# Attention with sixteen heads of 16: an earlier start of the score maxima and shared partitions for the last keys

**Profile.** The page is one execution under the profiler, slowest core; times in us unless marked ns, Lnnn a source line. Parts: engine busy times, 40 slices in busy tenths (PEclk is TensorE's granted clock), DMA queues, the critical chain, the costliest instruction groups (busy, mean ns, idle before and its releaser), DMA issues. The chain is left out here.

```text
span 1320.3 us, 23200 instructions
## 1 busy us (share of the span) xinstructions
PE 1162.5 (88%) x8748; PEld 770.7 (58%) x8752; DVE 1001.3 (76%) x1874; ACT 861.7 (65%) x1303; POOL 315.0 (24%) x348
## 2 busy tenths in 40 slices
PE   7999999858774888799899999887997999999997
PEld 3677677534221444467466666645883666666654
DVE  6888788296767885394888999766986998998654
ACT  5877778474443888332677777655885777777553
POOL 3000000100352000000153645501660356265100
PEclk8999999959995998989899999999999999999989
DMA  7999989102474000721699999624645999998600
GB/s 275 182 187 186 192 167 178 64 0 74 94 134 74 2 3 2 164 101 49 112 198 189 203 180 173 106 96 147 185 132 123 173 182 187 177 168 158 121 1 8
DMA packets 450835, 170.02 MB, mean 129 GB/s; under 512 B 437161, under 2 KB 437545, under 8 KB 449065
## 3 DMA queue, kind: packets, MB, share of 16 engines
q1 hardware_dynamic: 450736, 168.72, 61.7%
HBM read 58.84 MB, written 0.26 MB: 45 GB/s over the span
## 5 line engine op out<-in xcount | busy, mean ns | idle before, releaser
L462 PE MATMUL ps<-ctxT,L_xattn_qk 128*128 128x512 f16 x1152 | 269.5, 384 | 0.8 <-DVE L_xattn_mx L742 0.5
L766 DVE SCALAR_TENSOR_TENSOR arena<-L_xattn_sm,L_xattn_rr,arena 128x1024 f16<-128x1024 f32 x192 | 261.1, 1400 | 9.4 <-ACT arena L612 9.4
L597 ACT ACTIVATE L_xattn_sm<-L_xattn_sm,L_xattn_mx 128x2048 f32<-128x2048 f32 x96 | 192.3, 2003 | 73.5 <-DVE L_xattn_mx L742 72.0
L612 ACT ACTIVATE arena<-L_xattn_sm,L_xattn_rr 128x1024 f16<-128x1024 f32 x192 | 210.0, 1141 | 5.2
L462 PEld LDWEIGHTS ps<-ctxT,L_xattn_qk 128*128 128x128 f16 x1152 | 112.3, 99 | 129.5 <-issue 9.0
L484 PE MATMUL ps<-arena,ctx 128*128 128x256 f16 x1488 | 177.6, 273 | 0.0
L484 PEld LDWEIGHTS ps<-arena,ctx 128*128 128x128 f16 x1488 | 145.4, 98 | 31.8
L742 DVE CUSTOM_DVE_ANT_0 L_xattn_sm<-ps,L_xattn_bias 128x1024 f32<-128x1024 f32 x96 | 117.0, 1219 | 53.3 <-issue 53.2
L742 DVE CUSTOM_DVE_ANT_0 L_xattn_sm<-ps,L_xattn_bias,L_xattn_mx 128x1024 f32<-128x1024 f32 x96 | 123.2, 1284 | 2.1 <-DVE L_xattn_mx L742 1.5
L475 PE MATMUL ps<-arena,ctx 128*128 128x128 f16 x1488 | 100.1, 221 | 9.8 <-DMA arena<-arena 9.6
L475 PEld LDWEIGHTS ps<-arena,ctx 128*128 128x128 f16 x1488 | 91.7, 99 | 25.0 <-DMA arena<-arena 13.3
(11 more groups left out here) (585 smaller groups left out, 2114.0 us busy)
## 6 DMA issues: line engine op xcount, KB each, us to landing
L_ffn_ring<-in_L_ffn_experts SPq DMA_DIRECT2D x34, 384.0 KB, 3.6
arena<-in_L_xattn_w SPq DMA_DIRECT2D x36, 320.0 KB, 3.8
arena<-in_L_ffn_experts SPq DMA_DIRECT2D x8, 768.0 KB, 8.9
arena<-in_L_xattn_w SPq DMA_DIRECT2D x6, 640.0 KB, 7.5
arena<-arena SPq DMA_TRANSPOSE x193, 4.5
arena<-in_L_ffn_codes SPq DMA_DIRECT2D x1, 3072.0 KB, 11.8
arena<-in_L_attn_w SPq DMA_DIRECT2D x1, 2163.0 KB, 19.5
arena<-in_L_attn_w SPq DMA_DIRECT2D x2, 1026.0 KB, 5.1
```

Of the source, the lines that this page charges most:

```text
L462: last = nc.tensor.matmul(ps[:, at, :], qk[:, h // 2, qp, h % 2, b * P:(b + 1) * P], k.ctxT[:, cp, b, at * 512:(at + 1) * 512], start=(a = ...
L597: nc.scalar.activation(sm[:, u % 2, :], sm[:, u % 2, :], ACT.Exp, bias=mx[:, u % 2, 1:2], scale=-1.0, accum_out=rs[:, u % 2:u % 2 + 1]).th ...
L612: nc.scalar.mul(pp[:, u % 2, 0, at], sm[:, u % 2, at], rr[:, u % 2:u % 2 + 1]).then_inc(s.p_high, 1)
L766: nc.vector.scalar_tensor_tensor(pp[:, u % 2, 1, at], sm[:, u % 2, at], rr[:, u % 2:u % 2 + 1], pp[:, u % 2, 0, at], ALU.mult, ALU.subtrac ...
```

**Timings so far.**

| what | value |
|---|---|
| time, median of 3 | 1318.96 us (1318.61 to 1323.48) |
| profiled execution | 1322.07 us, its span 1320.3 us |
| mean granted TensorE clock, share of full | 0.947 |
| busy over the span | PE 1162.5 us (88%), DVE 1001.3 us (76%), ACT 861.7 us (65%), POOL 315.0 us (24%) |
| maxima of scores, L2780 | 128 times, mean 686 ns |
| softmax exponentials of the loop, L2605 | 128 times, mean 684 to 685 ns |

**Reference program.**

```python
y_dca = y[:, -DCA:, :]                      # the last 16 context rows of each batch
y_main = y[:, :-DCA, :]
kv_dca = (y_dca @ Wkv_dca + bkv_dca).reshape(b, DCA, 2, H, HD)
k_dca = _ln(kv_dca[:, :, 0], kn_dca_w, kn_dca_b)
v_dca = kv_dca[:, :, 1]
q = _ln((x @ Wq + bq).reshape(b, s1, H, HD), qn_w, qn_b)
kv = jnp.concatenate([y_main @ Wk + bk, y_main @ Wv + bv], axis=-1).reshape(b, s2, H, 2 * HD)
k = _ln(kv[..., :HD], kn_w, kn_b)
v = kv[..., HD:]
ctx = softmax(q k^T * SCALE) v              # _attn, per head
ctx_dca = softmax(q k_dca^T * SCALE) v_dca
return (ctx + ctx_dca) @ Wo + bo
```

**Change tried.** From group 11 on (`EARLY`) TensorE issues three score tiles per group, ahead of the products of the group two later; VectorE takes their maxima, 15 by the end of the groups and five after. A score matmul now waits for its own bank or for its pair's. The last keys of both batches stand on 32 partitions of one tile instead of 16 partitions of two; their normalisation, transposes and scores are made at earlier groups. Squares for the query and last-key variance go to ScalarE. In groups 2 and later the `beside` work stands between the variance and the scaling. The last keys' exponential comes after all groups, their division after the maxima, and their transpose and product stand in steps 1 and 2 of the loop, with two ScalarE copies.

```diff
...
+EARLY = 11
...
-        kvd = late[0:LAST, 1536:2560].rearrange("p (b j h d) -> p b j h d", b=B, j=2, h=NH)
+        kvd = late[0:B * LAST, 1536:2048].rearrange("p (j h d) -> p j h d", j=2, h=NH)
...
-                    if gi == 10:
+                    if gi == 7:
...
+                nc.gpsimd.tensor_copy(ctx_end[:], k.ctxT[:, :, :, CTX - LAST:])
...
+                for b in range(B):
+                    last = nc.gpsimd.tensor_copy(sel[:, b, :].rearrange("p (h y) -> p h y", h=8),
+                                                 k.ident[0:B * LAST, b * LAST:(b + 1) * LAST]
+                                                 .rearrange("p (a y) -> p a y", a=1).broadcast_to([B * LAST, 8, LAST]))
...
-                    if gi == 8:
+                    if gi == 6:
...
+            def s_task(task):
+                quarter, pair, which = task // 4, task // 2 % 2, task % 2
+                G, at = quarter // 4, quarter % 4
+                return G, at, pair, which, S_BANK[task % 3]
...
+                def scores(first, end):
+                    for task in range(first, end):
+                        G, at, pair, which, bank = s_task(task)
+                        b, a = G // 4, 2 * (G % 4) + pair
+                        ahead = task + 1 if which == 0 and task + 1 < end else task
+                        if ahead >= 3:
+                            pe.wait_ge(s.s_read, ahead - 2)
                         nc.tensor.matmul(ps[:, bank, :], qs[half(which), b, a, :],
                                          ks[b][half(which), 4 * at:4 * at + 4, a, :],
                                          start=True, stop=True).then_inc(s.s_ready, 1)
@@ -2353,6 +2361,8 @@
                     pe.wait_ge(s.m_ready, G + 1)
                     if G >= 2:
                         pe.wait_ge(s.o_ready, G - 1)
+                    if G == 1:
+                        pe.wait_ge(s.do_ready, 1)
                     if G == 5:
                         pe.wait_ge(s.oT_ready, 1)
...
-                    if gi == 8:
-                        pe.wait_ge(s.d_added, 1)
-                    if gi < 12:
-                        keep_busy(k, 5 if gi < 3 else 4 if gi < 8 else 6, 3)
-                    if gi + 2 < GROUPS:
-                        products(gi + 2)
-                        offsets(gi + 2)
-                    if gi == 0:
-                        xT_tensor(k, pe, k.xn, 4, n)
+                    if gi == EARLY:
+                        pe.wait_ge(s.q_turned, 16)
+                        for p in range(2):
+                            pe.wait_ge(turned[p], 16 * GROUPS // 4)
+                    if gi >= EARLY:
+                        scores(3 * (gi - EARLY), 3 * (gi - EARLY) + 3)
+                    else:
+                        keep_busy(k, 6, 3)
                     if gi == 1:
...
+                    if gi + 2 < GROUPS:
+                        products(gi + 2)
+                        offsets(gi + 2)
+                    if gi == 0:
+                        xT_tensor(k, pe, k.xn, 4, n)
                     if gi == 2:
                         pe.wait_ge(s.w_low, 2)
+                        pe.wait_ge(s.set, 2)
+                        for a, (cp, wpart) in enumerate(PARTS):
+                            last = nc.tensor.matmul(ps[0:B * LAST, 5, :], ctx_end[:, cp, :, :].rearrange("p b y -> p (b y)"),
+                                                    wdp[:, wpart, :], start=(a == 0), stop=(a == len(PARTS) - 1))
+                        last.then_inc(s.d_psum, 1)
+                    if gi == 6:
+                        pe.wait_ge(s.dn_ready, 1)
+                        for c in range(DC):
+                            last = nc.tensor.transpose(ps[:, 5, c * B * LAST:(c + 1) * B * LAST],
+                                                       kvd[:, 0, 8 * c:8 * c + 8, :].rearrange("p h d -> p (h d)"),
+                                                       k.ident[0:B * LAST, 0:B * LAST])
+                        last.then_inc(s.dT_psum, 1)
+                        pe.wait_ge(s.set, 4)
...
+                            last = nc.tensor.matmul(ps[:, 7, b * D:(b + 1) * D], sel[:, b, :],
+                                                    kvd[:, 1, :, :].rearrange("p h d -> p (h d)"), start=True, stop=True)
+                        last.then_inc(s.vrep_psum, 1)
...
-                    if gi == 10:
...
-                    if gi == 12:
+                    if gi == 9:
...
-                    if gi == 12:
-                        pe.wait_ge(s.q_turned, 16)
-                        for p in range(2):
-                            pe.wait_ge(turned[p], 16 * GROUPS // 4)
-                    if gi >= 12:
-                        scores(gi - 12, 0)
-                        scores(gi - 12, 1)
-                pe.wait_ge(s.dp_ready, 1)
-                for at in range(B * DC):
-                    last = nc.tensor.transpose(ps[:, 7, at * P:(at + 1) * P],
-                                               pd[:, 8 * at:8 * at + 8, :].rearrange("p h y -> p (h y)"), k.ident[:])
-                last.then_inc(s.dpT_psum, 1)
-                pe.wait_ge(s.dpT_ready, 1)
-                for b in range(B):
-                    for c in range(DC):
-                        last = nc.tensor.matmul(ps[:, 7, b * D + c * P:b * D + (c + 1) * P], pdT[:, b, c, :],
-                                                vdb[:, b, c, :, :].rearrange("p h d -> p (h d)"), start=True, stop=True)
-                last.then_inc(s.do_psum, 1)
-                scores(4, 0)
-                pe.wait_ge(s.do_ready, 1)
...
+                def turn_last():
+                    pe.wait_ge(s.dp_ready, 1)
+                    for at in range(B * DC):
+                        last = nc.tensor.transpose(ps[:, 3, at * P:(at + 1) * P],
+                                                   pd[:, 8 * at:8 * at + 8, :].rearrange("p h y -> p (h y)"), k.ident[:])
+                    last.then_inc(s.dpT_psum, 1)
+                def mix_last():
+                    pe.wait_ge(s.dpT_ready, 1)
+                    for b in range(B):
+                        for c in range(DC):
+                            last = nc.tensor.matmul(ps[:, 3, b * D + c * P:b * D + (c + 1) * P], pdT[:, b, c, :],
+                                                    vdb[:, b, c, :, :].rearrange("p h d -> p (h d)"), start=True, stop=True)
+                    last.then_inc(s.do_psum, 1)
+                scores(15, 18)
+                pe.wait_ge(s.dcent, 1)
                 maxima_turned(0)
-                scores(4, 1)
+                scores(18, 20)
                 for p in range(2):
                     pe.wait_ge(turned[p], 16 * GROUPS // 2)
                 pe.wait_ge(s.kn_ready, GROUPS)
...
-                        scores(step + AHEAD, 0)
+                        scores(4 * (step + AHEAD), 4 * (step + AHEAD) + 2)
+                    if step == 1:
+                        turn_last()
+                    if step == 2:
...
+                    if gi == 2:
+                        act.wait_ge(s.q_centred, 1)
+                        nc.scalar.activation(qsq, q.rearrange("p b h d -> p (b h) d"), ACT.Square, bias=k.zero[:])\
+                            .then_inc(s.q_squared, 1)
+                    if gi == 3:
+                        act.wait_ge(s.qvar, 1)
+                        nc.scalar.activation(qst[:, 1, :], qst[:, 1, :], ACT.Sqrt, bias=eps[:, 1:2], scale=1.0 / HW)\
+                            .then_inc(s.qstd, 1)
+                        act.wait_ge(s.d_centred, 1)
+                        nc.scalar.activation(dsq, kvd[:, 0, :, :], ACT.Square, bias=k.zero[0:B * LAST, :])\
+                            .then_inc(s.d_squared, 1)
                     if gi == 4:
-                        act.wait_ge(s.qvar, 1)
-                        nc.scalar.activation(qst[:, 1, :], qst[:, 1, :], ACT.Sqrt, bias=k.zero[:]).then_inc(s.qstd, 1)
-                    if gi == 7:
+                        act.wait_ge(s.dvar, 1)
+                        nc.scalar.activation(dst[:, 1, :], dst[:, 1, :], ACT.Sqrt, bias=eps[0:B * LAST, 1:2], scale=1.0 / HW)\
+                            .then_inc(s.dstd, 1)
+                    if gi == 6:
                         act.wait_ge(s.q2_ready, 1)
                         act.wait_ge(s.set, 3)
...
+                    if gi == 7:
+                        act.wait_ge(s.dT_psum, 1)
+                        nc.scalar.activation(kdT[:].rearrange("p c b y -> p (c b y)"), ps[:, 5, 0:B * DC * LAST], ACT.Identity,
+                                             bias=cols[:, 1:2], scale=cols[:, 0:1]).then_inc(s.dT_ready, 1)
...
-                    if gi == 9:
-                        act.wait_ge(s.dvar, 1)
...
-                    if gi == 11:
-                        act.wait_ge(s.dT_psum, 1)
...
-                    if gi == 14:
-                        act.wait_ge(s.dcent, 1)
-                        nc.scalar.activation(pd, pd, ACT.Exp, bias=k.zero[:], scale=HS).then_inc(s.dexp, 1)
```

(113 more changed lines are left out.)

83 lines of the change are left out of this document (18 added, 65 removed).

**Estimate beforehand.** The set-up of one attention stage was taken to delay the whole kernel, with no engine busy throughout its last 36.6 us. Terms -9 - 2 - 1.5 - 2.5 + 1.5 = -13.5 us gave 1305.5 us, range 1299 to 1314.

**Effect.** The edit hardly moved the run time (-0.49%).

The changed kernel takes 1314.17 us (median; 1311.38 to 1318.45), the kernel before 1320.02 us beside it on the same chips: ratio 0.9951, 95% interval 0.9937 to 0.9966, so 6.5 us less (4.5 to 8.3). The profiled execution took 1312.07 us, its span 1310.4 us.

A forecast was written before the change was run, and what follows sets the result against it.

The forecast's parts named there:

- About 3 us of VectorE work leave, of which I count 2: Set-up groups: two batches on 32 partitions halve operations and squares go to ScalarE; counted as -2 us.
- The three waits: Between group 12's scaling and the loop: VectorE's waits for score tiles, 10.7 us together, go; counted as -9 us.
- the table loads: Exponential between two groups loads a 1.28 us table, the square root after it reloads its own; without them -1.5 us.
- the earlier start: Score tiles start one group earlier, filling VectorE while the transposes run; -2.5 us.
- the last keys in the loop: Two ScalarE copies of 0.58 us and the last keys' matmuls inside the busy loop cost nearly their length; +1.5 us.
- The halved operations: Set-up: two batches on 32 partitions halve operations such as the 1.39 us scaling; part of the 2 us counted.
- The rival I named: Scores wait for banks, work between variance and scaling delays keys: 1.5 us more per group, near 1321 us; no separate chance.

The follow-up runs named there:

- the kernel with the middle repaired: Changed kernel with scaling before beside work, the query's consumers a group later, and more unread TensorE matmuls from group 3 on: 1304.38 us, ratio to before 0.9873.

**Why the prediction was wrong: the direction right, a loss in the middle groups missed.**

The forecast was 1305.5 us, 13.5 us under the 1318.96 us then known. Measured were 6.5 us (ratio 0.9951, interval 0.9937 to 0.9966). The stage has a set-up, which makes the keys in 16 groups, and a loop; the last 16 rows' keys have an attention of their own. The main cause of the outcome: between the scaling of group 11 and the loop the change won 16.2 us, mostly by issuing the scores ahead of the products (with them behind again, all else changed, the kernel took 1323.86 us, ratio to before 1.0006, the stage 10.7 us longer than with the change), and up to group 11 it lost 9.0 us, in groups 6 to 10, because waits for GpSimd and TensorE were put ahead of the scaling of the keys and TensorE's clock fell to half behind them.

- **"About 3 us of VectorE work leave, of which I count 2": this is the step that failed.** The work did leave, the stretch did not shrink but grew by 9.0 us, 11 us off the forecast of this term. I took the early groups as a sum of VectorE work and did not follow who waits for whom once the query's and the last keys' steps stand two to four groups earlier. VectorE waited 5.75 us for a product on GpSimd in group 6 and 5.23 us for TensorE in group 7, with the keys unscaled, and TensorE waits for the scaled keys before its next products: a circle through two engines. With the scaling put first again and nothing else changed, 4.5 of the 9.0 us came back by group 11, and the kernel took 1309.42 us (ratio to before 0.9909).
- **Half of that loss is the clock.** TensorE stood idle 6.18 us, its granted clock read 0.50 afterwards, and six products took 2.74 instead of 1.46 us. The Trainium skill states in "TensorE: Matmul & The Clock Gate", Part 1, that the array's clock is gated to 1.2 GHz after idleness; the trace agrees, with 0.50 of the full 2.4 GHz in 370:380 us. Nineteen more unread matmuls in the idle stretch, with the waits left as they were, kept the clock at 1.00 in 360:390 us and brought 4.2 of the 9.0 us back by group 11; the kernel took 1310.05 us (ratio 0.9919, interval 0.9896 to 0.9942). The two parts are not independent shares, since the idle stretch is itself made by the waits. Putting the scaling first, the query's consumers a group later, and matmuls in the idle stretches, together brought all of it back: group 11 was scaled 47.62 us after group 0, against 47.61 us in the kernel before and 56.58 us in the changed one. That kernel took 1304.38 us (ratio to before 0.9873).
- **The other terms together came out larger than forecast, which hid part of the miss.** The three waits, the table loads, the earlier start and the last keys in the loop were put at -9 - 1.5 - 2.5 + 1.5 = -11.5 us; from group 11 to the stage's end the trace shows -16.4 us. So the sum of the traces is -16.4 + 9.0 = -7.4 us, where the forecast had -11.5 - 2 = -13.5 us.
- **The three waits of VectorE for score tiles (5.21, 3.01 and 2.46 us), counted as 9 us: they went, but the first was read wrongly, and the size was too small.** The order of scores and products alone is worth 10.7 us of the changed stage by the traces and 7.3 us by the medians (an estimate from the two intervals: 4.4 to 10.1 us). In the kernel before, the same order alone, with four tiles, won 4.8 us of the stage (ratio 0.9965): the 3.01 us went, the 5.21 us stayed at 4.87 us, and TensorE there waited 4.72 us for the transpose of the query. In the changed kernel that transpose is issued 7.5 us earlier and the wait is gone. So the early middle work, which cost 9.0 us as it was placed, probably is also what makes early scores possible; this is inferred.
- **The last keys in the loop, counted as a cost of 1.5 us beside the removed 2.46 us: right in direction.** With their transpose and product put back ahead of the loop, the stage took 2.7 us more, and the kernel 1317.68 us (ratio to before 0.9968, an interval that overlaps the changed kernel's). No cost in the loop can be seen: it took 106.17 us after and 106.39 us before, by first exponential and stage's end.
- **The halved operations were read too large.** The 1.39 us scaling on 16 partitions had a GpSimd operation beside it (the squaring of the same 16x512 values took 0.70 us in the kernel before); on 32 partitions it took 0.41 us.
- **The rival I named** (the chain of keys held back by the work between variance and scaling, each group 1.5 us longer, 1321 us in all) was the right mechanism in the wrong groups: that order cost 4.5 us by group 11 by itself, about 9 us with the clock and the waits that followed it, and nothing visible in groups 11 to 15. I gave it too little weight in the sum.
- **The table load between two groups (1.5 us) and the earlier start (2.5 us)** were not measured apart. From the scaling of group 11 to the first exponential, scores behind the products cost 11.0 us and the last keys ahead of the loop 3.8 us; of the 16.2 us won there, 1.4 us would be left for both if the parts added up, which was not tested. The loads themselves went: three of 1.28 us stand before the loop in the kernel before, one in the changed kernel.
- **How much was left on the table:** with the work between variance and scaling only in groups 2 to 5, the query's consumers in group 7 and the gaps filled, the kernel took 1299.53 us (ratio 0.9850, interval 0.9829 to 0.9872). The 13.5 us were to be had, with another order in the middle.
- **What bounds the end of the set-up now** is, by the trace, the last group's split and transpose: TensorE waited 3.08 us for it and ScalarE 4.27 us for TensorE before the first exponential. In the kernel with the middle repaired neither a full clock there (1307.48 us) nor two instead of three maxima per group (1306.29 us) moved the stage by more than 0.2 us. No run made the split or the transpose faster.

**What to carry to other kernels.**

When work is moved earlier in the order of an in-order engine, ask first what it waits for and which other engine waits for what stands behind it; here the work saved on VectorE brought nothing against waits of 5.75 and 5.23 us. A stall on TensorE can count twice, as here, where the products behind it took 2.74 instead of 1.46 us at half the clock. So after any reordering compare the granted clock of the stretch, and test it with unread matmuls in the gap before changing the order again. Put work that is only consumed later behind the link of the chain that another engine waits for, unless its inputs are surely ready.

**What the runs showed of the hardware that was not expected.**

- Unread matmuls can shorten a kernel: 19 of them in one idle stretch took 5.2 us off the stage (4.2 us by the medians). Repairs of the order without them did not add up: the scaling first took 5.8 us off the stage (5.5 by the medians), the query's products a group later 3.3 us (0.4, not clear of the noise), both together 2.5 us (2.4). With the clock kept as well, the scaling first and the query's consumers later took 9.8 us off the stage.
- The same instructions did not get the same clock in every execution. In the changed kernel TensorE stood idle 2.36 and 2.16 us in two groups in a row, the six products behind the second gap took 1.47 us, and the clock of 355:360 us read 1.00. The kernel with the scores behind the products has the same instructions up to there and gaps of 2.36 and 2.15 us, and its clock read 0.66, the products took 2.74 us and group 5 was scaled 1.4 us later:

```profile
355.90 1.47 PE L2337 MATMUL ps<-arena,ctxT 128*128 128x512 f16 x6 [2.16 <-DVE L_xattn_p L2707]
```

```profile
356.54 2.74 PE L2337 MATMUL ps<-arena,ctxT 128*128 128x512 f16 x6 [2.15 <-DVE L_xattn_p L2707]
```

  So one trace alone can mislead by 1 to 2 us in such a stretch; by group 11 the two were 0.25 us apart again.
- The same VectorE operation had two lengths. The centring of the query, 128x512, took 0.69 us in the kernel before, with no GpSimd operation beside it, and 1.59 us after, where a GpSimd operation with two inputs from 347.42 us on overlapped it (timeline of VectorE and of GpSimd, after):

```profile
347.53 1.59 DVE L2733 TENSOR_TENSOR L_xattn_ks<-L_xattn_ks,L_xattn_qst 128x512 f32<-128x512 f32 x1
```

```profile
347.42 1.15 POOL L2301 TENSOR_TENSOR L_xattn_p<-L_xattn_p 128x512 f16<-128x512 f32 x1
```

  With the scaling put first the GpSimd operation (346.51 us, 1.16 us long) had ended before the same centring began at 348.11 us, and the centring took 0.69 us again.

  The Trainium skill says in "Trainium Architecture — The Big Picture", section "What this means for kernel authors", that VectorE and GpSimd contend for one shared port pair; these rows agree with it, 1.04 us of overlap beside 0.90 us more and none beside none. The last keys' scaling on 32 partitions shows the same: 0.41 us in the changed kernel with GpSimd idle, 1.22 us in the kernel with the scaling first, beside such a GpSimd operation.
